# Roots of the local stage on ScalarE by logarithm and exponential, a bias as a matrix row, and a new order of a step

## The diff under test

The reciprocal norm roots: VectorE clamps the sums from below, ScalarE takes the logarithm, the exponential of minus half of it and the square of this guess, and VectorE makes one refining step of two operations. The layer norm's root is ScalarE's logarithm and exponential. The feed-forward part's second bias becomes row 86 of the last chunk of W2, met by a row of ones in hT; the operations on `midb` go away. The lists of a step of TensorE, ScalarE, VectorE and GpSimd get a new order: the first score group's softmax of every unit and the second group's maximum, difference and sums stand at the end of the step that makes the scores. ScalarE's tables are loaded from the set with logarithm and exponential in place of that with exponential.

```diff
-ROOT_GAIN = 256.0 / 3.0
+TINY = 1e-24
+SUM_SCALE = 2.0 ** 16
+GUESS_SCALE = 2.0 ** 8
+ROOT_GAIN = 2.0 ** -7
...
+    sp.dma_start(lw.w2[ROWS[2]:ROWS_ONE[2], :, 2, :], w["L1_ffn_b2"].partition_broadcast(1)).then_inc(lw.w2_loaded, 16)
...
-            ins = pe.matmul(MX[1][:, 0:D], hT[0:ROWS[c], c, :], w2[0:ROWS[c], UNITS[j][0], c, :],
+            ins = pe.matmul(MX[1][:, 0:D], hT[0:ROWS_ONE[c], c, :], w2[0:ROWS_ONE[c], UNITS[j][0], c, :],
...
@@ -1307,18 +1311,18 @@
             if unit(next):
                 project_qk(next, 0)
                 project_qk(next, 1)
+            if unit(this):
+                transpose_probs(this, 0)
             if whole(next):
                 project_qk(next, 2)
-            if unit(this):
-                transpose_probs(this, 0)
             if whole(this):
                 transpose_probs(this, 1)
-            if whole(next):
-                project_qk(next, 3)
             if unit(this):
                 attend(this, 0)
             if whole(this):
                 attend(this, 1)
+            if whole(next):
+                project_qk(next, 3)
             if unit(next):
                 project_v(next, 0)
             if unit(this):
@@ -1330,29 +1334,29 @@
             if unit(next):
                 transpose_heads(next, 1)
                 project_v(next, 1)
+            if whole(next):
+                transpose_heads(next, 2)
+                transpose_heads(next, 3)
             if whole(this):
                 transpose_normed(this)
-            if whole(next):
+            if unit(next):
                 scores(next, 0)
             if whole(this):
                 gate_rows(this)
                 up_rows(this)
             if whole(next):
-                transpose_heads(next, 2)
-                transpose_heads(next, 3)
+                scores(next, 1)
             if whole(this):
                 down(this, 0)
                 down(this, 1)
                 down(this, 2)
             if unit(next + 1):
                 transpose_x(next + 1)
-            if unit(next):
-                scores(next, GROUPS_OF(UNITS[next]) - 1)
...
+        def root_guess(n, half):
+
+            at = HALVES[n] + half + 1
+            act.wait_ge(sums_ready, at)
+            act.activation(log[:, half], sums[:, half], ACT.Ln, scale=SUM_SCALE).then_inc(log_done, 1)
+            act.wait_ge(log_done, at)
+            act.activation(guess[:, half], log[:, half], ACT.Exp, scale=-0.5).then_inc(guess_made, 1)
+            act.wait_ge(guess_made, at)
+            need(act, product_done, at - 2)
+            act.activation(guess2[:, half], guess[:, half], ACT.Square, scale=GUESS_SCALE).then_inc(guess_squared, 1)
...
+        def ln_power(i):
+
+            a = WHOLES[i]
+            act.wait_ge(ln_step, LN * (a + 1))
+            act.activation(lnr[:, a % 2, 0:1], mv[:, a % 2, 1:2], ACT.Ln, bias=lb.epsilon[:]).then_inc(ln_log, 1)
+            act.wait_ge(ln_log, a + 1)
+            act.activation(lnr[:, a % 2, 1:2], lnr[:, a % 2, 0:1], ACT.Exp, scale=-0.5).then_inc(ln_root, 1)
...
         def step(this, next):
-            if unit(this):
-                exp(this, GROUPS_OF(UNITS[this]) - 1)
+            if whole(this):
+                exp(this, 1)
             if unit(next):
                 square(next, 0)
                 square(next, 1)
+            if unit(this):
+                copy_probs(this, 0)
             if whole(next):
                 square(next, 2)
-            if unit(this):
-                copy_probs(this, 0)
             if whole(this):
                 copy_probs(this, 1)
-            if whole(next):
-                square(next, 3)
+            if unit(next):
+                root_guess(next, 0)
             if unit(this):
                 copy_attn(this, 0)
                 copy_attn(this, 1)
+            if whole(next):
+                square(next, 3)
+            if unit(next):
+                copy_values(next, 0)
+                keep_keys(next)
+            if whole(next):
+                root_guess(next, 1)
             if whole(this):
+                ln_power(this)
                 act.preload_act_table_set("gelu_and_others")
             if unit(next):
-                keep_keys(next)
-                copy_values(next, 0)
                 copy_head(next, 0)
                 copy_head(next, 1)
+            if whole(next):
+                copy_head(next, 2)
+            if whole(this):
+                copy_normed(this)
+            if whole(next):
+                copy_head(next, 3)
+            if whole(this):
+                gelu(this)
+            if unit(next):
                 copy_values(next, 1)
             if whole(this):
-                copy_normed(this)
-                gelu(this)
-            if whole(next):
-                copy_head(next, 2)
-                copy_head(next, 3)
+                act.preload_act_table_set("natural_log_exp_and_others")
+            if unit(next):
+                exp(next, 0)
             if unit(next + 1):
                 shift_x(next + 1)
-            if whole(this):
-                act.preload_act_table_set("exp_and_others")
-            if whole(next):
-                exp(next, 0)
...
         def sum_squares(n, p):
 
-            base = NF * (HALVES[n] + p // 2)
+            half = p // 2
             dve.wait_ge(squared, PIECES[n] + p + 1)
             cols = slice(8 * (p % 2), 8 * (p % 2) + 8)
-            dve.tensor_reduce(factor[:, p // 2, 0, cols], by_head(squares[:, p, :]), AX, ALU.add).then_inc(root_step, 1)
+            dve.tensor_reduce(sums[:, half, cols], by_head(squares[:, p, :]), AX, ALU.add).then_inc(squares_summed, 1)
             if p % 2 == 1:
-                minus_a = factor[:, p // 2, 0, :]
-                dve.wait_ge(root_step, base + 2)
-                dve.scalar_tensor_tensor(minus_a, minus_a, -1.0, floor[:], ALU.mult, ALU.min).then_inc(root_step, 1)
-
-        def root(n, half, k):
-
-
-
-
-
-            base = NF * (HALVES[n] + half)
-            minus_a, y, t = factor[:, half, 0, :], factor[:, half, 1, :], factor[:, half, 2, :]
-            if k == 0:
-                need(dve, normed, NORMS[n])
-            dve.wait_ge(root_step, base + 3 + k)
-            if k == 0:
-                ins = dve.scalar_tensor_tensor(y.bitcast(I32), minus_a.bitcast(I32), -0.5, magic[:], ALU.mult, ALU.add)
-            elif k in (1, 4):
-                ins = dve.tensor_tensor(t, y, y, ALU.mult)
-            elif k in (2, 5):
-                ins = dve.tensor_tensor(t, t, minus_a, ALU.mult)
-            elif k == 3:
-                ins = dve.scalar_tensor_tensor(y, t, 3.0, y, ALU.add, ALU.mult)
-            elif k == 6:
-                ins = dve.scalar_tensor_tensor(t, t, 40.0 / 3.0, t, ALU.add, ALU.mult)
-            else:
-                ins = dve.scalar_tensor_tensor(y, t, 80.0, y, ALU.add, ALU.mult)
-            ins.then_inc(root_step, 1)
+                dve.wait_ge(squares_summed, PIECES[n] + p + 1)
+                dve.tensor_scalar(sums[:, half], sums[:, half], TINY, None, ALU.max).then_inc(sums_ready, 1)
+
+        def root(n, half):
+
+            at = HALVES[n] + half + 1
+            dve.wait_ge(guess_squared, at)
+            dve.tensor_tensor(product[:, half], sums[:, half], guess2[:, half], ALU.mult).then_inc(product_done, 1)
+            need(dve, normed, NORMS[n])
+            dve.wait_ge(product_done, at)
+            dve.scalar_tensor_tensor(factor[:, half], product[:, half], -3.0, guess[:, half], ALU.add, ALU.mult)\
+                .then_inc(root_found, 1)
 
         def normalise_last(n):
 
-            dve.wait_ge(root_step, NF * (HALVES[n] + 2))
+            dve.wait_ge(root_found, HALVES[n] + 2)
             dve.wait_ge(joined, PIECES[n] + 4)
-            r = factor[:, 1, 1, 8:16].unsqueeze(2).broadcast_to([P, 8, HD])
+            r = factor[:, 1, 8:16].unsqueeze(2).broadcast_to([P, 8, HD])
             dve.tensor_tensor(by_head(heads[:, 3, :]), by_head(heads[:, 3, :]), r, ALU.mult).then_inc(normed_last, 1)
...
         def new_x(j):
             a, t = WHOLES[j], UNITS[j][1]
             dve.wait_ge(ffn_out, a + 1)
-            dve.wait_ge(midb_done, a + 1)
-            dve.scalar_tensor_tensor(x_all[:, t, :], MX[1][:, 0:D], valid[:, t:t + 1], midb[:], ALU.mult, ALU.add)\
+            dve.scalar_tensor_tensor(x_all[:, t, :], MX[1][:, 0:D], valid[:, t:t + 1], mid[:, j % 2, :], ALU.mult, ALU.add)\
                 .then_inc(x_done, 1)
 
         def new_mid(i):
             a, t = WHOLES[i], UNITS[i][1]
             dve.wait_ge(attn_out, i + 1)
             need(dve, mid_shifted, a)
-            need(dve, midb_done, a - 1)
             dve.scalar_tensor_tensor(mid[:, i % 2, :], MX[1][:, 0:D], valid[:, t:t + 1], x_all[:, t, :], ALU.mult, ALU.add)\
                 .then_inc(mid_done, 1)
 
         def step(this, next):
-            if unit(this):
-                g = GROUPS_OF(UNITS[this]) - 1
-                row_max(this, g)
-                subtract_max(this, g)
```

(121 more changed lines are left out.)

## The program it belongs to

```python
def attn_layer(x, Wqkv, qs, ksc, Wo):              # 16 heads of 64
    q, k, v = split(x @ Wqkv)
    q = l2norm(q) * qs                             # t / max(norm(t), 1e-12), per row and head
    k = l2norm(k) * ksc
    q = q * cos * scale + rotate_half(q) * sin * scale
    k = k * cos / scale + rotate_half(k) * sin / scale
    out = local_attention(q, k, v)                 # window of 32, softmax(8 * q @ k.T)
    return out @ Wo
def ffn_layer(x, g, bln, W1, b1, W2, b2):          # hidden 341
    xn = (x - mu) / sqrt(var + 1e-05) * g + bln
    a, gate = split(xn @ W1 + b1)
    return a * gelu(gate) @ W2 + b2
for i in range(6):
    x = attn_layer(shift_tokens(x), ...) + x
    x = ffn_layer(shift_tokens(x), ...) + x
```

## Where the time went without the edit

| | before |
|---|---|
| time, median of 3 | 416.63 us (413.64 to 417.74) |
| the profiled execution's own time | 413.95 us |
| its span, slowest core (all cores) | 412.2 us (403.4 to 412.2) |
| granted TensorE clock by core | 0.880 to 0.956 |
| TensorE busy | 338.9 us, 82% |
| VectorE busy | 290.8 us, 71% |
| ScalarE busy | 223.1 us, 54% |
| GpSimd busy | 193.0 us, 47% |
| chain that ended last | PE 32%, POOL 25%, issue 19%, DVE 19%, ACT 2% |

### Profiler output for the unedited kernel

How to read it: one execution, slowest core, us unless ns; L and a number is a source line. 1 busy time by engine, 2 the same in 40 slices (tenths; PEclk the granted TensorE clock), 3 DMA queues, 4 the chain that set the end, 5 groups by cost and what they waited for, 6 DMA issues and landing times.

```text
span 412.2 us, 9686 instructions; the slowest of 8 cores (403.4 to 412.2 us)
## 1 busy us (share of the span) xinstructions
PE 338.9 (82%) x3726; PEld 239.3 (58%) x3726; DVE 290.8 (71%) x763; ACT 223.1 (54%) x431; POOL 193.0 (47%) x219
## 2 busy tenths in 40 slices
PE   3986997986987999999988878887898888787574
PEld 2874683842454675756666555655566565655473
DVE  2456698635395968869696988979796969879402
ACT  1345613422443656676666757585767667565522
POOL 3554015625162654736274564746473755746200
PEclk9999888776586788888899999999999999999756
DMA  7949981000101010250106110250107010101000
GB/s 198 247 108 264 264 256 56 2 0 2 25 2 51 3 51 4 65 175 2 53 2 190 52 54 2 68 173 15 40 2 229 12 53 2 52 2 54 2 2 13
DMA packets 19513, 29.29 MB, mean 71 GB/s; under 512 B 6912, under 2 KB 14283, under 8 KB 18699
## 3 DMA queue, kind: packets, MB, share of 16 engines
q1 hardware_dynamic: 19379, 28.63, 24.6%
q10 hardware_dynamic: 88, 0.04, 0.0%
HBM read 21.98 MB, written 0.13 MB: 54 GB/s over the span
## 4 chain that ended last, share of the span: by engine, by line
PE 32%; POOL 25%; issue 19%; DVE 19%; ACT 2%; DMA 1%; SPq 0%; POOLq 0%; DVEq 0%; ACTq 0%
POOL heads L1704 13%; PE bank L1215 7%; POOL probs L1718 6%; POOL heads L1712 4%; PE bank L1197 3%; PE bank L1286 3%; DVE row_top L1560 2%; PE bank L1293 2%; DVE probs L1566 2%; DVE rowsum L1570 2%; POOL lnr L1735 2%; DVE xn_all L680 2%; PE bank L1210 2%; PE bank L1301 2%; PE bank L378 1%
## 5 line engine op out<-in xcount | busy, mean ns | idle before, releaser
L1712 POOL TENSOR_TENSOR heads<-heads,factor 128x512 f32<-128x512 f32 x38 | 45.1, 1202 | 48.3 <-DVE factor L1545 48.3
L1704 POOL TENSOR_TENSOR heads<-kept,turned 128x512 f32<-128x512 f32 x50 | 63.0, 1270 | 8.5 <-DVE turned L1509 8.4
L1718 POOL TENSOR_TENSOR probs<-probs,rowinv 128x512 f32<-128x512 f32 x25 | 25.6, 1042 | 85.4 <-DVE rowinv L1573 85.4
L1173 PE MATMUL bank<-wqkv,xs 128*128 128x512 f32 x100 | 54.9, 675 | 0.9 <-ACT xs L1397 0.9
L1560 DVE TENSOR_REDUCE row_top<-bank 128x8 f32<-128x512 f32 x25 | 17.3, 691 | 35.0 <-PE bank L1215 34.4
L1503 DVE TENSOR_TENSOR kept<-bank,cos_l 128x512 f32<-128x512 f32 x50 | 34.2, 685 | 3.8 <-ACT squares L1402 3.8
L1197 PE MATMUL bank<-ident,heads 128*128 128x128 f32 x200 | 31.2, 293 | 6.8 <-POOL heads L1712 6.8
L1402 ACT ACTIVATE squares<-bank 128x512 f32<-128x512 f32 x50 | 27.9, 597 | 12.5 <-PE bank L1173 6.5
L1259 PEld LDWEIGHTS bank<-wo,aT 128*128 128x128 f32 x208 | 27.3, 212 | 12.1 <-ACT aT L1430 11.8
L1509 DVE TENSOR_TENSOR turned<-bank,sin_l 128x512 f32<-128x512 f32 x50 | 34.1, 681 | 0.0
L1517 DVE TENSOR_REDUCE factor<-squares 128x8 f32<-128x512 f32 x50 | 33.8, 675 | 0.0
(11 more groups left out here) (214 smaller groups left out, 749.3 us busy)
## 6 DMA issues: line engine op xcount, KB each, us to landing
wqkv<-in_L_ffn_Wqkv SPq DMA_DIRECT2D x6, 1536.0 KB, 8.5
v_win<-v_raw SPq DMA_DIRECT2D x13, 256.0 KB, 3.1
v_win<-v_raw SPq DMA_DIRECT2D x24, 128.0 KB, 3.1
w<-in_L_ffn_W SPq DMA_DIRECT2D x6, 341.0 KB, 8.1
w_ew<-in_L_ffn_ew SPq DMA_DIRECT2D x2, 512.0 KB, 5.2
w<-in_L_ffn_W SPq DMA_DIRECT2D x2, 384.0 KB
s_wk<-in_L_xattn_W_K SPq DMA_DIRECT2D x1, 512.0 KB, 5.7
s_wq<-in_L_xattn_W_Q SPq DMA_DIRECT2D x1, 512.0 KB, 7.4
```

The lines of the kernel that those rows point to most:

```text
L1173: ins = pe.matmul(PIECE[p][:], xs[:, 0:P], wqkv[:, layer % 2, first:first + 512], start=True, stop=True)
L1704: pool.tensor_tensor(heads[:, p, :], kept[:, p, :], turned[:, p, :], ALU.add).then_inc(joined, 1)
L1712: pool.tensor_tensor(h, h, r, ALU.mult).then_inc(normed, 1)
L1718: pool.tensor_tensor(p, p, r, ALU.mult).then_inc(probs_done, 1)
```

## A guess before measuring

The prediction took the kernel to be bound by latency handed from engine to engine; a step of 22.0 us against 22.75, 0.8 us less times eleven, gave near 9 us, so 407.5 us, range 399 to 416 us.

## Measured

Slower: a run takes 7.8% more time than it did.

| | before | after |
|---|---|---|
| time, median of 4 | 416.26 us (413.64 to 417.74) | 448.20 us (446.04 to 449.10) |
| ratio | | 1.078, 95% interval 1.072 to 1.084 |
| the profiled execution's own time, span | 413.95 us, 412.2 us | 449.1 us, 446.9 us |
| TensorE busy | 338.9 us, 82% | 353.2 us, 79% |
| VectorE busy | 290.8 us, 71% | 280.4 us, 63% |

The account below looks back on a forecast made before the run.

Parts of the forecast that it names:

- The step that failed: Turn of the normed rows on TensorE: about 13.6 us after the first rotation, with the layer norm's root quicker on ScalarE.
- new x to first rotation: Start of a step: less softmax work stands between the new x and the first rotation, 2.7 us instead of 4.9.
- first rotation to the turn of the normed rows: Middle of a step: normed rows wait for GpSimd's third piece and two transpose groups, about 13.6 us instead of 12.7.
- turn of the normed rows to the next new x: End of a step: the transposes no longer stand there and the second scores do, 5.7 us against 5.1 before.
- whole: One full step of the local stage: 22.0 us against 22.75, 0.8 us less, about eleven times.
- The other side that was named: ScalarE's queue: first root's three operations delay attention copies and fourth square, 1.2 us a step, about 421 us; slower 0.08.
- TensorE's new order: TensorE turns the third and fourth pieces before the normed rows, priced at 0.9 us a step.
- From the first rotation to GpSimd's first normalisation: First norm root moved to ScalarE and VectorE: GpSimd gets it after 6.7 us instead of 7.24, a gain of 0.5 us.

## Afterwards

### Why the prediction was wrong

**Main cause.** The layer norm's logarithm and exponential were put into ScalarE's in-order list ahead of the gelu table load and of the copies of the first two pieces of turned heads. ScalarE stood idle 2.6 us for VectorE's statistics, loaded the table for 1.28 us, and only then made copies whose input had been ready for 4.6 us. TensorE, which needs the copied bank for the third piece, idled 2.44 us and then ran its eight turns at half the clock, 2.16 us. With the two copies moved ahead of the root, and nothing else, the kernel took 414.05 us instead of 448.2, beside 414.83 for the kernel before; with the root alone put at that place in the kernel before, it took 464.08 us.

**The step that failed.** The prediction said that the normed rows would be turned about 13.6 us behind the first rotation, "though the layer norm's root on ScalarE is itself quicker". It was 16.0 us, and that is most of the error of the step. In us, for one step each; the predicted 5.7 is what is left of the 22.0:

| part of a step (rounded) | before | predicted | changed kernel | copies moved |
|---|---|---|---|---|
| new x to first rotation | 4.9 | 2.7 | 3.0 | 3.0 |
| first rotation to the turn of the normed rows | 12.7 | 13.6 | 16.0 | 13.3 |
| turn of the normed rows to the next new x | 5.1 | 5.7 | 6.3 | 6.0 |
| whole | 22.8 | 22.0 | 25.3 | 22.2 |

The root is quicker on ScalarE: two operations of 0.30 and 0.20 us against GpSimd's 0.55. The prediction priced the operation and not its place. What had to be asked is when the root's input arrives and what stands behind it in the same list. The kernel before shows both, behind the first rotation at 274.48:

```profile
280.55 1.28 ACT L1466 ACT_TABLE_LOAD   x1
...
283.51 0.59 ACT L1376 COPY kT<-bank 128x512 f32<-128x512 f32 x1 [0.78 <-PE bank L1197]
...
284.88 1.17 ACT L1385 COPY qT<-bank 64x512 f32<-64x512 f32 x2 [0.79 <-PE bank L1197]
...
285.48 0.15 DVE L1583 TENSOR_SCALAR lnr<-mv 128x1 f32<-128x1 f32 x1
...
286.16 0.55 POOL L1735 TENSOR_TENSOR lnr<-lnr,minus_half 128x1 f32<-128x1 f32 x1
```

The root's input was there 11.2 us behind the first rotation, and the first two head copies were due at 9.0 and 10.4 us. The table load ran early, while ScalarE had nothing else to do; in the changed list it stands behind the root and waits with it. No term of the prediction held the head copies back.

**The other side that was named.** The prediction's way to a slower kernel was that the three operations of the first norm root on ScalarE would hold back the attention copies and the fourth square, by 1.2 us a step, to 421 us. It was the right engine and mechanism, ScalarE's in-order list, with the wrong operations. Those did hold the attention copies back, by about 1 us (TensorE had gone on from the attention to the fourth projection at 299.62, the copies began at 300.88), but the sum of x and attention, mid, was written 9.3 us behind the first rotation, against 8.9 in the kernel before, so only 0.4 us later. The 421 us and the range up to 416 us were too low, also because no idle TensorE was priced at a lower clock.

**TensorE's new order.** Turning the third and fourth pieces of heads ahead of the normed rows was priced at 0.9 us a step. With the two head copies moved, and this order left, the normed rows were turned at 13.3 us, close to the 13.6 forecast, so the price was about right. The order does not explain the 16.0 us: with the normed rows turned first, and the late copies left, they were turned at 13.1 us again, but the next new x came 9.2 us behind them and not 6.0, as the two other pieces and the scores waited for the late copies, and the kernel still took 441.3 us.

**What was right.** From the new x to the first rotation it was to be 2.7 us instead of 4.9, and was 3.0. From the first rotation to GpSimd's first normalisation it was to be 6.7 instead of 7.24, and was 6.1. A whole step was to take 22.0 us; with the copies moved it took 22.1 us at the full clock, against 22.76 before. That so good an agreement came of terms of which some were 0.3 us too low and others 0.3 to 0.6 us too high is in part luck. A gain of 0.6 us a step was thus there, under a loss of 3.4 us.

**Of that gain little would have reached the metric.** With the copies moved the kernel took 414.05 us against 414.83, not 9 us less, though its steady step is 0.6 us shorter. In one execution of it the four cores at clocks of 0.937 to 0.946 had spans of 398.6 to 404.5 us, where in one of the kernel before on the same chip four cores at 0.948 to 0.953 had 402.7 to 406.0; the four at 0.873 to 0.878 had 408.2 to 409.9 us, against 410.7 to 411.8 at 0.879 to 0.886. On the slowest cores the eleven steps took 254.9 us (105.52 to 360.42), against 254.8 in the kernel before. The traces name two steps that took the gain back. In the first of the eleven TensorE waited 2.66 us for ScalarE's copies of the shifted x, and the step took 23.94 us against 21.77. And a later step (269.25 to 293.90) took 24.65 us against 22.80: TensorE paused 2.26 us in the middle of the attention, which the trace puts down to no other engine, and the clock fell to 0.50 behind it. Seven of the eight cores have such a pause, of 1.7 to 3.6 us, at the same place. The eighth paused 0.89 us, kept the clock and had a span of 393.7 us, against 398.1 to 401.3 of the five others at clocks of 0.935 or more. What makes the pause is open.

### What to carry to other kernels

Moving a small operation to another engine moves a wait with it: price the time at which its input arrives against what stands behind it in the new engine's in-order list, not only its duration. A table load that stands behind that operation in the list waits with it; put everything whose input is ready earlier ahead of both. When a wait leaves TensorE idle, add the slower work behind the gap: here 2.1 us of waiting came with 1.3 us of lower clock.

### What the runs showed of the hardware

**The clock.** In every steady step of the changed kernel's slowest core the granted clock fell from 1.00 to 0.50, the lower of the two levels (1.2 GHz), behind 2.22 to 2.45 us without a matmul. The same gap did not always do it: on core 4 the clock stayed at 1.00 behind gaps of 2.22 and 2.44 us in two steps in a row. With nine idle transposes in the gap, the longest wait left in a steady step was 1.46 us and the clock stayed at 1.00. In the run with the normed rows turned first, gaps of 1.2 to 1.4 and 0.7 us with one short transpose between them stood ahead of a fall to 0.50 in two steps of three, and of none in the third. The Trainium skill, "TensorE: Matmul & The Clock Gate", Part 1, says that the gate knows these two levels and follows how busy the array has been; the trace agrees in these steps. Up to about 205 us the slowest core's upper level was 0.81 and not 1.00, in the changed kernel and in the one before, and other cores of the same executions had 1.00 there.

**A tiny VectorE operation beside GpSimd.** The second root's product, 128x16 in and out of SBUF, took 1.20 us where the first root's took 0.16, and in the step shown it ended at 306.51, with GpSimd's joins (303.87 to 306.47); the last piece's normalisation took 1.30 us beside a GpSimd multiplication of the same kind. In the step shown of the kernel before it was the other way round: VectorE started first and took 0.69 us, and GpSimd's multiplication, begun 0.04 us later, took 1.55 us instead of 1.04. The Trainium skill, "SBUF — State Buffer", section "Who interferes with whom", says that a VectorE operation with both inputs in SBUF shuts out, or is shut out by, a GpSimd operation that reads SBUF until the first one is done. The trace agrees. It is no part of the loss: from mid to the statistics it was 1.67 us in the changed kernel and 1.59 in the kernel before.

**A table load without a tail.** The gelu table load (307.82, 1.28 us) starts 0.02 us behind the operation ahead of it, and the next copy starts at 309.12, 0.02 us behind the load. The Trainium skill, "ScalarE: Activation LUTs", "What ACT_TABLE_LOAD costs", adds a drain of about 1.38 us to each switch to another set; in this trace no such time stands on either side of the load, and the measurement decides. The 2.6 us of idle time ahead of the root end with the statistics.
